# Exceptional rows redone inside the slice stage as three extra tiles

## The edit

The separate stage is taken out. The list of the marked rows is still made first; the marked rows get the factor 0 (`keep`) in the slice weights of their own tiles, so they add nothing to the slice sums there. The search for edges, the gathers, the softmax and the sums of the three repair tiles are cut into small pieces, and at each of the 64 slice tiles every engine does one piece (repair tile `e` begins at slice tile 6 + 17 e). The pieces of the third repair tile run past the last slice tile. The repaired rows then go through the slice stage as tiles 64 to 66, without those that stand for nobody, and through the output stage likewise; their output rows are scattered to the output after all other stores. Picking the edge values becomes three wide operations in place of 24 small ones; GpSimd takes most of the scaling of the gathered rows from VectorE. The loops of the slice stage are unrolled. The flag is read after the slice stage, and a dense path that is taken then redoes that stage. Four weight loads wait until the repair no longer needs the memory they share with it.

```diff
@@ the stage that is taken out, between the scan and the slice stage @@
-            with ExitStack() as c8:
...
-                        XS = 11
-                        find(0)
-                        find(1)
-                        soften(0)
-                        for e in range(2, EXC):
-                            find(e)
-                            soften(e - 1)
-                            add(e - 2)
-                        soften(EXC - 1)
-                        add(EXC - 2)
-                        add(EXC - 1)
-                        nc.vector.tensor_reduce(over_flag[:], over[:], AX.X, ALU.max).then_inc(flag_max, 1)
-                        dve.wait_ge(flag_all, 1)
-                        nc.vector.tensor_scalar(over_int[:], over_flag[:], 0.0, None, ALU.is_gt).then_inc(flag_done, 1)
-                        dve.wait_ge(flag_done, 1)
...
-                        fetch(0)
-                        fetch(1)
-                        gather(0)
-                        for e in range(2, EXC):
-                            fetch(e)
-                            gather(e - 1)
-                        gather(EXC - 1)
-                        for e in range(EXC):
-                            pool.wait_ge(xadded, e + 1)
-                            pool.indirect_dma_start(
-                                out=x_rows, out_offset=bass.IndirectOffsetOnAxis(ap=rows_of[:, e:e + 1], axis=0),
-                                in_=xresid[:, e, 0:C], in_offset=None,
-                                bounds_check=N - 1, oob_is_err=False).then_inc(xput, 16)
-                        pool.wait_ge(flag_max, 1)
-                        nc.gpsimd.partition_all_reduce(over_flag[:], over_flag[:], P, bass.bass_isa.ReduceOp.max).then_inc(flag_all, 1)
-                        pool.wait_ge(xput, 16 * EXC)
@@ the slice stage, which now holds that work @@
+        scan.close()
...
+        x_sb = sb("x_2", [P, NT + EXC, C])
+        big = sb("big", [P, N + KX * ROW])
+        xrow, xnear = big[:, 0:N], big[:, N:N + KX * ROW].rearrange("p (k c) -> p k c", k=KX)
...
+            def extra(tile, offset):
+                return [(e, tile - X_FIRST - X_EACH * e - offset) for e in range(EXC)]
+            def xscale(eng, g):
+                rows = xnear[:, 4 * g:4 * g + 4, 0:C].rearrange("p k (h d) -> p k h d", h=H)
+                return eng.tensor_tensor(rows, rows, xw[:, 4 * g:4 * g + 4, :].unsqueeze(3).broadcast_to([P, 4, H, D]), ALU.mult)
+            def by_vector(e, g):
+                return e == EXC - 1 and g % 2 == 0
+            def vectors_share(e):
+                return sum(by_vector(f, g) for f in range(e) for g in range(XG))
+            def pools_share(e):
+                return e * XG - vectors_share(e)
+            X_SOFT, X_SCALE, X_ADD = 26, 29, 36
+            X_END = X_FIRST + X_EACH * (EXC - 1) + X_ADD + 1
...
+                    step(v.tensor_scalar(keep[:, 0:NT], exc[:], -1.0, 1.0, ALU.mult, ALU.add))
...
+                    def find_edges(e, r):
+                        if r < 6:
+                            if r == 0:
+                                dve.wait_ge(xrow_in, 16 * (e + 1))
+                                wait(dve, xpicked, 3 * e)
+                            for c in range(2 * r, min(2 * r + 2, NCH)):
+                                ins = v.max(vals[:, 8 * c:8 * c + 8], xrow[:, bounds[c]:bounds[c + 1]])
+                            if r == 5:
+                                ins.then_inc(xmaxed, 1)
+                        elif r < 12:
+                            if r == 6:
+                                dve.wait_ge(xmaxed, e + 1)
+                            for c in range(2 * (r - 6), min(2 * (r - 6) + 2, NCH)):
                                 at = slice(8 * c, 8 * c + 8)
...
+                                ins = v.max_index(where[:, at], vals[:, at], xrow[:, bounds[c]:bounds[c + 1]])
+                            if r == 11:
+                                ins.then_inc(xscanned, 1)
+                        elif r == 12:
                             dve.wait_ge(xscanned, e + 1)
...
+                            list_step.base, list_step.n = e * XL, 0
...
+                        elif r == 14:
+                            v.tensor_tensor(picked[:], keys[:, 0, :].unsqueeze(1).broadcast_to([P, KX, CAND]),
+                                            key[:, e % 2, 0:KX].unsqueeze(2).broadcast_to([P, KX, CAND]), ALU.is_equal).then_inc(xpicked, 1)
+                        elif r == 15:
+                            dve.wait_ge(xpicked, 3 * e + 1)
+                            v.tensor_tensor(picked[:], picked[:], vals[:].unsqueeze(1).broadcast_to([P, KX, CAND]),
+                                            ALU.mult).then_inc(xpicked, 1)
+                            dve.wait_ge(xpicked, 3 * e + 2)
+                            wait(dve, xsoft, XS * e)
+                            v.tensor_reduce(xedge[:], picked[:], AX.X, ALU.add).then_inc(xpicked, 1)
+                    def soften(e, r):
+                        if r == X_SOFT:
+                            soft_step.base, soft_step.n = e * XS, 0
+                            dve.wait_ge(xpicked, 3 * (e + 1))
+                            dve.wait_ge(xresid_in, 16 * (e + 1))
+                            soft_step(v.tensor_scalar(xgone[:], key[:, e % 2, 0:KX], 0.0, -BIG, ALU.is_equal, ALU.mult))
+                            soft_step(v.tensor_tensor(xs[:], xedge[:].unsqueeze(2).broadcast_to([P, KX, H]),
+                                                      we[:].unsqueeze(1).broadcast_to([P, KX, H]), ALU.mult))
+                            soft_step(v.tensor_tensor(xs[:], xs[:], xgone[:].unsqueeze(2).broadcast_to([P, KX, H]), ALU.add))
+                            soft_step(v.tensor_tensor(xs[:], xs[:], xresid[:, e, C:TAB].unsqueeze(1).broadcast_to([P, KX, H]), ALU.add))
+                        elif r == X_SOFT + 1:
+                            dve.wait_ge(xnear_in, 16 * KX * (e + 1))
+                            soft_step(v.tensor_tensor(xz[:], xnear[:, :, C:ROW], xs[:], ALU.add))
+                            soft_step(v.scalar_tensor_tensor(xz[:], xz[:], 0.2, xz[:], ALU.mult, ALU.max))
+                            soft_step(v.tensor_reduce(xstat[:, 0, :], xz[:].rearrange("p k h -> p h k"), AX.X, ALU.max))
+                            soft_step(v.tensor_tensor(xz[:], xz[:], xstat[:, 0, :].unsqueeze(1).broadcast_to([P, KX, H]), ALU.subtract))
+                            assert soft_step.n == XT
+                        elif r == X_SOFT + 2:
                             dve.wait_ge(xexped, e + 1)
...
+                            soft_step(v.tensor_reduce(xstat[:, 1, :], xw[:].rearrange("p k h -> p h k"), AX.X, ALU.add))
+                            soft_step(v.reciprocal(xstat[:, 2, :], xstat[:, 1, :]))
+                            assert soft_step.n == XS
+                            v.tensor_tensor(xw[:], xw[:], xstat[:, 2, :].unsqueeze(1).broadcast_to([P, KX, H]),
+                                            ALU.mult).then_inc(xnormed, 1)
+                        elif X_SCALE <= r < X_SCALE + XG:
+                            if by_vector(e, r - X_SCALE):
+                                dve.wait_ge(xnormed, e + 1)
+                                xscale(v, r - X_SCALE).then_inc(xscaled_v, 1)
+                        elif r == X_ADD:
+                            dve.wait_ge(xsummed, (e + 1) * XG)
+                            v.tensor_tensor(x_sb[:, NT + e, :], xresid[:, e, 0:C], p_x[:], ALU.add).then_inc(xadded, 1)
+                    def extras(tile):
+                        for e, r in extra(tile, 0):
+                            if 0 <= r <= X_ADD:
+                                find_edges(e, r)
+                                soften(e, r)
...
+                    def weights(tile):
+                        u, step = tile % 2, weight_step
+                        step.base, step.n = tile, 0
+                        dve.wait_ge(ex_done, tile + 1)
+                        step(v.reciprocal(top[:, u, INV_SUM, :], top[:, u, SUM, :]))
+                        wait(dve, t1_done, tile - 3)
+                        wait(dve, sum_done, tile - 3)
+                        v.scalar_tensor_tensor(by_head(sw[:, tile % 4, :]), by_head(ex[:, u, :]), keep[:, tile:tile + 1],
+                                               top[:, u, INV_SUM, :].unsqueeze(2).broadcast_to([P, H, G]),
+                                               ALU.mult, ALU.mult).then_inc(sw_done, 1)
...
+                    for tile in range(NT):
+                        q, j = divmod(tile, TQ)
+                        shift(tile)
+                        if tile > 0:
+                            weights(tile - 1)
+                        if q + 1 < XQ:
+                            if j == 0:
+                                dve.wait_ge(x2_in, (q + 2) * 16)
+                            norm.turn(dve, q + 1, j)
+                        if tile + 3 < NT:
```

(169 more changed lines are left out.)

711 lines of the change are left out of this document (403 added, 308 removed).

## What the kernel has to compute

```python
def gnn(x, adj):                       # x: layernorm(x), 8192 x 256; 8 heads of 32
    h = (x @ W.T).reshape(n, H, D)
    attn = s_src[:, None, :] + s_dst[None, :, :] + adj[:, :, None] * We[:, 0] + be
    attn = where(adj[:, :, None] > 0, attn, -inf)
    attn = softmax(leaky_relu(attn, 0.2), axis=1)
    return einsum('ijh,jhd->ihd', attn, h).reshape(n, H * D) + x @ Wr.T + br

def ffn(x):                            # x: layernorm of the sum so far
    fx, xm = x @ W_fx.T + b_fx, x @ W_x.T + b_x
    sw = softmax((xm @ W_slice.T + b_slice) / temp)      # per head, 64 slices
    st = einsum('nc,ng->gc', fx, sw) / (sw.sum(0) + 1e-5)   # over all 8192 rows
    ot = hydra(st)                     # small: 64 slices x 512
    return einsum('gc,ng->nc', ot, sw) @ out_w.T + out_b

x = x + gnn(layernorm(x), adj)
x = x + ffn(layernorm(x))
```

## Where the time went without the edit

| what | value |
|---|---|
| median of three runs | 2019.77 us (2016.3 to 2027.53) |
| the profiled execution | 2023.66 us, span 2021.9 us |
| TensorE busy | 1688.0 us (83%) |
| VectorE busy | 1563.6 us (77%) |
| ScalarE busy | 1234.2 us (61%) |
| GpSimd busy | 1139.1 us (56%) |
| mean granted TensorE clock | 0.927 of full |

### Its profile

How to read it: one execution, slowest core, us unless ns; L and a number is a source line. 1 busy time by engine, 2 the same in 40 slices (tenths; PEclk the granted TensorE clock), 3 DMA queues, 4 the chain that set the end, 5 groups by cost and what they waited for, 6 DMA issues and landing times. The chain is left out here.

```text
span 2021.9 us, 25527 instructions
## 1 busy us (share of the span) xinstructions
PE 1688.0 (83%) x5952; PEld 1032.8 (51%) x5952; DVE 1563.6 (77%) x4603; ACT 1234.2 (61%) x1655; POOL 1139.1 (56%) x992
## 2 busy tenths in 40 slices
PE   6996899999999999999999998402238989985798
PEld 5783455555555555555555555302224444444677
DVE  4663899999999999999999999377636777754222
ACT  1336888888888888888888885000007888871000
POOL 1332788888888887778888887327502222220530
PEclk9998999999999999999999999656668999996799
DMA  4676888889888888888898885143133222110376
GB/s 117 194 256 233 338 334 342 340 339 341 342 340 341 341 340 340 342 341 342 341 344 340 341 341 175 31 174 112 33 108 118 81 76 98 57 64 20 93 201 184
DMA packets 136362, 466.76 MB, mean 231 GB/s; under 512 B 26142, under 2 KB 87675, under 8 KB 127735
## 3 DMA queue, kind: packets, MB, share of 16 engines
q1 hardware_dynamic: 88818, 360.36, 47.3%
q0 software_dynamic: 38224, 96.85, 14.5%
q10 hardware_dynamic: 9216, 8.39, 1.2%
HBM read 435.74 MB, written 51.25 MB: 241 GB/s over the span
## 5 line engine op out<-in xcount | busy, mean ns | idle before, releaser
L694 POOL DMA_INDIRECT near<-node_table,column x640 | 793.9, 1240 | 214.2 <-issue 195.3
L596 PE MATMUL p_f<-adj,fold_diag 128*128 128x512 f32 x1024 | 486.9, 611 | 17.5 <-DMA payload<-in_lane_up 15.6
L660 ACT ACTIVATE seen<-adj 128x8192 bf16<-128x8192 f32 x64 | 450.0, 7031 | 49.0 <-DMA adj<-in_adj 39.5
L665 ACT ACTIVATE seen<-adj 128x8192 bf16<-128x8192 f32 x64 | 448.9, 7015 | 0.1
L609 PE MATMUL p_o<-near,ident 128*128 128x256 f32 x1280 | 298.4, 389 | 0.0
L596 PEld LDWEIGHTS p_f<-adj,fold_diag 128*128 128x128 f32 x1024 | 186.3, 193 | 207.8 <-issue 178.6
L609 PEld LDWEIGHTS p_o<-near,ident 128*128 128x128 f32 x1280 | 243.8, 195 | 31.6
L596 PE MATMUL p_f<-half,fold_diag 128*128 128x512 f32 x512 | 234.4, 601 | 0.0
L1468 POOL TENSOR_TENSOR slice_sum<-slice_sum,sw 128x512 f32<-128x512 f32 x63 | 82.1, 1303 | 211.8 <-DVE sw L1346 204.4
L530 DVE TENSOR_TENSOR near<-near,w 128x1280 f32<-128x1280 f32 x128 | 190.3, 1488 | 0.1
L1386 ACT ACTIVATE ex<-logit,top 128x64 f32<-128x64 f32 x512 | 170.7, 337 | 1.2 <-issue 1.0
(11 more groups left out here) (295 smaller groups left out, 2764.7 us busy)
## 6 DMA issues: line engine op xcount, KB each, us to landing
adj<-in_adj SPq DMA_DIRECT2D x64, 4096.0 KB, 14.6
slice_weights_t<-sw_t SPq DMA_DIRECT2D x64, 256.0 KB, 2.0
wt<-slice_weights_t SPq DMA_DIRECT2D x64, 256.0 KB, 2.9
near<-node_table,column POOLq DMA_INDIRECT x640
node_table<-row_out SPq DMA_DIRECT2D x64, 132.0 KB, 3.3
residual_rows<-x_sb SPq DMA_DIRECT2D x8, 1056.0 KB, 5.4
resid<-residual_rows SPq DMA_DIRECT2D x64, 132.0 KB, 2.8
x_sb<-in_x SPq DMA_DIRECT2D x8, 1024.0 KB, 7.7
```

The lines of the kernel that those rows point to most:

```text
L596: mm = pe.matmul(p_f[u][:, at], fold_diag[:, g * P:(g + 1) * P], src, start=j == 0, stop=j == FOLDS - PAIRS - 1)
L660: nc.scalar.activation(seen[:], adj[:, u, :], ACT.Sign, accum_out=count[:, tile:tile + 1]).then_inc(counted, 1)
L665: nc.scalar.activation(seen[:], adj[:, u, :], ACT.Abs, accum_out=total[:, tile:tile + 1]).then_inc(counted, 1)
L694: pool.indirect_dma_start(out=near[:, n * SLOTS + k, :], out_offset=None, in_=node_table, in_offset=bass.IndirectOffsetOnAxis(ap=by, axis= ...
```

## On the chip

Faster: a run takes 2.9% less time than it did.

The changed kernel takes 1961.04 us (median of 4 runs, 1953.9 to 1965.93) against 2018.89 us of the kernel before beside it: a ratio of 0.971 with a 95% interval of 0.9686 to 0.9733. It is faster by 58 us. The profiled execution took 1965.93 us, its span is 1964.0 us (2021.9 before). The forecast was 1955 us, 1910 to 2000.

A forecast was written before the change was run, and what follows sets the result against it. TensorE bounds slice tiles before, VectorE where they carry repair. Middle stage starts near 1738 instead of 1818 us: 80 gained, 12 given back at the end, 64 to 68 net; forecast 1955 us, range 1910 to 2000.

The forecast's parts named there:

- The main cause: Between scan and middle stage: serial repair and most of the passage behind it leave the path; 80 us gained, 12 given back.
- The head start: Start of slice stage: tiles start right after the list of rows, second slice sum near 1327 us instead of 1529.2.
- The longer tiles: Slice tiles 6 to 56: VectorE takes over the bound, 5.6 to 5.8 us a tile; 64 tiles take 355 us, not 294.
- the even spread: Slice tiles 6 to 56: 100 us of added VectorE repair work counted as 1.9 us on each tile.
- TensorE's added sums: Slice stage: summing gathered rows on TensorE, 26.9 us in the stretch read before, mostly hides under VectorE.
- The tail: Behind the last slice tile: 60 us serial; softmax, scaling, summing 20, norm 8, three slice tiles 22, reading the flag 10.
- The end: Output stage: three more output tiles and the scatter behind all stores cost about 12 us.

## Review

### Why the prediction was right, and which step of it missed

**The main cause.** The prediction said that letting the slice tiles start right after the list of rows takes the serial repair off the path, and that most of that is given back. This is what happened: the second tile's slice weights start 194.6 us sooner, and 67 us come back as longer tiles, 59 us as a tail behind the last regular tile and 10 us in the middle and output stage, 58 us net. That the overlap makes the gain, and not the leaner form of the repair, is shown by a run in which only the starting point of the repair was moved behind the last regular tile: 2051.98 us, 1.6% slower than the kernel before, where the changed kernel took 1961.04 us.

**The head start: right.** The second slice sum was forecast near 1327 us and starts at 1330.1.

**The longer tiles: the size nearly right, the even spread wrong.** The forecast was 5.6 to 5.8 us for the tiles that carry repair (its own terms, 3.6 us of VectorE in a tile and 1.9 added, make 5.5) and 61 us for all; measured are 6.0 us on these tiles and 67 us for all. That VectorE takes over the bound from TensorE holds where the scans are: on four such tiles it is busy 21.95 of 22.36 us, and with most scans left out the same four take 16.90 us, of which TensorE is busy 16.80. Over the stretch VectorE went from 71% to 90% busy and did 115 us more, where 100 were forecast. The step that missed is that this work lies evenly on the tiles, 1.9 us each, and sets the length of all of them. When most scans were left out, VectorE was busy 49 us less and the stretch shortened by 21 us. As good as all of it came from fourteen of the thirty tiles that lost scans, 21.8 us for 23.3 us less of VectorE. The other sixteen together returned 1.2 us. Most of them lie around ScalarE's table loads, at every eighth tile: four such tiles took 21.2 us with the scans and 21.4 without, with VectorE busy 19.6 and 12.7 us. The rest lie beside the sums of the gathered rows; on nine tiles with these sums TensorE is busy 46.7 of 48.2 us, and VectorE 41.8. So removed work returns only a part: without the picks VectorE was busy 16 us less and the stretch 9 us shorter, without scans, picks and scaling 88 us less and 41 us shorter. With three quarters of TensorE's sums left out as well, 19 us of the lengthening remained; by tile, 14 of them lie where the key sorts and the softmax are, which no run took out. That 67 us came out near 61 is in part luck, as the table loads and TensorE's sums have no place in the even spread.

**TensorE's added sums: forecast to hide mostly, and mostly exposed where they lie beside regular tiles.** Two of the three repair tiles are summed there. Leaving out three quarters of the sums, on top of scans, picks and scaling, took 12.7 us of TensorE's busy time from the stretch and shortened it by 9.4 us, and the tail by 9.3. What the sums alone cost with all else in place was not run; TensorE's 97% on their nine tiles says that they are not hidden there either.

**The tail: right in its sum, by two errors that cancel in part.** Forecast were 60 us: 20 for the third repair tile's softmax, scaling and sums, 8 for its norm, 22 for the three extra tiles, 10 for the flag. Measured are 64.0: 28.6 until the third repair tile is added (6.1 of them waiting for its last gathers, which the forecast left out), some 4 for the norm, 20.5 for the extra tiles and 10.8 until the middle stage. So the third repair tile was sized 9 us too small and its norm 4 us too large. The flag is read in the 10.8 us; what fills them no run shows. Beginning the repair four slice tiles earlier took 14.3 us off this tail and put 15.8 us onto the tiles, 6.3 of them a wait for the first row fetch; the time, 1961.94 us, did not move. What leaves the tail comes back on the tiles for the most part.

**The end: near in its sum, not in its place.** 12 us were forecast for the three output tiles and the scatter, and 10.5 us were measured behind the slice stage. Cut at the first output addition on VectorE, 4.6 of them lie before it, where nothing was forecast, and 5.9 behind it. In the other eight runs, whose code is the same here, the end was 4.0 to 9.4 us longer than in the kernel before.

In the profiles the head start came 3 us short, the tiles 6 and the tail 4 longer than forecast, and the end 1.5 shorter, so that 58 us were gained where 64 to 68 were forecast; the median lies 6 us above the forecast time.

### What to carry to other kernels

A serial repair stage can be dealt out over a pipelined stage in small pieces, and it pays even where the pieces fill the engine that had slack on average: here 195 us of head start were worth 58 us. Count what is given back at each of three places, the tiles that carry the pieces, the tail that starts when the carrier stage ends first, and the stages behind. Ask tile by tile, not by the average, which engine ends it: work added to an engine counts nearly in full on tiles that this engine ends, and little on tiles that another ends later. Here the scans cost 21.8 us on fourteen tiles and 1.2 us on sixteen others, and over the stretch 0.4 to 0.5 us of time came back for each us of VectorE's busy time taken away.

### What the runs showed of the hardware that was not expected

Some instructions of VectorE and GpSimd stop each other for their whole length. In the kernel before, marking the rows, an operation on 64 columns, took 0.38 us (groups by line, 1262 to 1470 us):

```profile
L951 DVE TENSOR_SCALAR exc<-off 128x64 f32<-128x64 f32 x1 | 0.4, 381 | 0.0
```

In the changed kernel GpSimd clears a large buffer at that moment (timeline; the second part is around a pick):

```profile
1292.96 12.21 POOL L1363 MEMSET big<- 128x14528 f32 x1 [18.48 <-POOLq L557]
...
1293.39 11.82 DVE L1051 TENSOR_SCALAR exc<-off 128x64 f32<-128x64 f32 x1
...
1538.26 3.42 DVE L1117 TENSOR_TENSOR picked<-picked,vals 128x2112 f32<-128x2112 f32 x1
...
1538.10 1.36 POOL L1413 TENSOR_TENSOR slice_sum<-slice_sum,sw 128x512 f32<-128x512 f32 x1 [0.28 <-DVE sw L1184]
1539.42 4.03 POOL L1030 TENSOR_TENSOR big<-big,xw 128x1024 f32<-128x1024 f32 x1
```

The same operation now takes 11.82 us and ends with the clearing. The pick, 2.35 us by itself, starts while GpSimd's slice sum runs, until 1539.46, and then needs some 2.2 us more; GpSimd's scaling, begun at 1539.42, ends at 1543.45, some 1.8 us after the pick. The Trainium skill says in SBUF — State Buffer, section Who interferes with whom, that the two engines share a pair of ports, which certain instructions of VectorE and those of GpSimd take as an exclusive lock for a whole instruction, and that the one that comes second "fully blocks". This trace agrees: 11.82 us for 0.38, and 4.03 us for a scaling that took 1.91 us at 1547.90 in the same profile. Others were not stopped: the 33 maximum scans took 0.91 to 0.93 us each.

So handing the twelve scalings beside the regular tiles to GpSimd, where they took 27.2 us, saved VectorE nothing: with all scaling back on VectorE it was busy 323.0 us in the stretch instead of 322.1, and the stretch took 359.3 us instead of 356.7. The 11.8 us at the start were not tested by a run; the load of the first rows may have hidden some of them.
